# Keys and values of the last cross attention, made in the Kronecker stage instead of beside the attention

## The chip, the cores and the metric

The program is one kernel that runs on one core of one Trainium2 chip. The metric is the device time of one execution, in microseconds (us). The kernel is one launch in which a whole decoder of four layers runs; a profile is one further execution, recorded by the hardware profiler.

## The reference, cut to what matters

The decoder adds twelve sublayers to x (16 batches x 112 rows x 256, float32), three for each layer. Two of the twelve are touched. `ctx_1024` (16 x 375 x 256) is an input, so the keys and values of the last cross attention depend on nothing that the decoder computes.

```python
def _L0_ffn_ref(x, W_up, A_up, B_up, scale_up, bias_up, W_down, A_down, B_down, scale_down, bias_down):
    E = 64; TOP_K = 2
    def kmoe(x_flat, W_router, A, B, scale, bias, d_in1, d_in2, d_out1, d_out2, top_k):
        logits = x_flat @ W_router.T
        vals, idx = jax.lax.top_k(logits, top_k)
        probs = jax.nn.softmax(vals, axis=-1)
        xs = x_flat.reshape(-1, d_in1, d_in2)
        Ag = A[idx]
        Bg = B[idx]
        Y = jnp.einsum('nkoi,nij,nkpj->nkop', Ag, xs, Bg)
        out = jnp.einsum('nkop,nk->nop', Y, probs).reshape(-1, d_out1 * d_out2)
        return out * scale + bias
    x_flat = x.reshape(-1, 32 * 32)
    h = kmoe(x_flat, W_up, A_up, B_up, scale_up, bias_up, 32, 32, 64, 64, 2)
    h = jax.nn.gelu(h, approximate=False)
    y = kmoe(h, W_down, A_down, B_down, scale_down, bias_down, 64, 64, 32, 32, 2)
    return y.reshape(*orig_shape[:-1], 256)

def _L3_xattn_ref(query, key, value, Wq, bq, Wk, bk, Wv, bv, Wo, bo):
    # 16 heads of 16; called with query = layernorm(x), key = value = ctx_1024
    q = split_heads(query @ Wq.T + bq)
    k = split_heads(key @ Wk.T + bk)
    v = split_heads(value @ Wv.T + bv)
    scores = jnp.einsum('bhqd,bhkd->bhqk', q, k) / np.sqrt(16)
    weights = jax.nn.softmax(scores, axis=-1)
    out = jnp.einsum('bhqk,bhkd->bhqd', weights, v)
    return out.transpose(0, 2, 1, 3).reshape(b, -1, 256) @ Wo.T + bo
```

## The kernel before, in words

The program is a list of fourteen stages that run one after the other, each a class with `weights` (what is loaded ahead of it) and `build` (one program for each engine). x stays in SBUF all the time (`core.x`); `core.y` is a second array of that size, used by the stages as they like. Each stage's SP program calls `run.prefetch`, which loads the weights of the stage behind it. There is no planner: the order of the work on each engine is the order of the written calls, and engines wait for each other on semaphores.

**The Kronecker stage** (class L0Kron, lines 1079 to 1609; about 1018 to 1347 us of the span) is the feed-forward sublayer of layer 0. A row of 1024 numbers is a 32 x 32 matrix X, and each row has two experts. After a part with layer norm and router, the stage is a list of turns, ORDER (line 1099), for two chunks of rows (0 and 1): `t_` transposes the expert choice, `a_` and `b_` gather each row's A or B table by a matmul with a one-hot matrix (8 turns), `u` multiplies X from inside (7 turns, 64 matmuls of 32x32 by 64 columns in each), `y` multiplies from outside (7 turns of 32 matmuls), `w` and `f` make the logits of the second router, and `v` and `z` are the same products for the way down. The products of up and down are made of very many small matmuls: 9392 in this stage.

A turn fills two PSUM banks, `even(n) = 2 * (n % RING)` and the next, with RING = 4 (line 1096): all eight banks. VectorE copies the first bank of a turn and ScalarE the second. `banks_free` (line 1450) lets TensorE begin turn n when the copies of turn n - RING are done. In the `y` turns VectorE takes both banks, and ScalarE runs the gelu behind it (line 1386). SP's program is short: `run.prefetch`; the normalised x rows from `core.y` to DRAM (line 1161) and, when they are there, `load(0)` (line 1184), four transfers of the first chunk's rows in the shape that the products need; a wait for the last turn of u0; `load(1)` (line 1186) for the second chunk, into the same tile; and at the end, for each chunk, `store` of the z turns' results and `give_back`, which brings them into `core.y`. Between line 1162 and `give_back`, `core.y` holds nothing that is needed.

**The last cross attention** (class L3Cross, lines 3838 to 4325; about 3106 to 3452 us) has 16 batches of 4 steps, 64 steps; a step is the attention of 4 of the 16 heads of one batch. In step i (n = i // 4, r = i % 4) TensorE makes, in this order: the scores of step i + 1 (line 4207); the transposed scores of step i (4217); a piece of work for other batches that depends on r; the attend matmuls of step i - 1 (4231); for r = 2 the output projection of batch n - 2; and the transposed maxima of step i + 1. The pieces are:

- r = 0: the second half of the keys of batch n + 1 (4188), and its queries (4180);
- r = 1: the first part of the values of batch n + 1 (4194, 8 matmuls);
- r = 2: the second part of the values (4 matmuls), and the transposition of batch n + 2's rows (210);
- r = 3: the spread of the divisors of batch n - 1, and the first half of the keys of batch n + 2.

Between these pieces TensorE waits for VectorE's maxima of step i + 1: three reductions (line 4012) over the score banks, one behind the other; the piece goes behind the first or the second of them and the attend matmuls behind the third. The scores of step i + 1 go into the banks that these leave free. ScalarE takes the exponentials (4128) and copies the attend results (4135); it and VectorE also copy keys, values and queries out of PSUM, with their biases. Keys go into a staging tile, and SP rearranges them by eight transfers for a batch into the layout by heads (line 3920); SP also loads the context (3904), three batches ahead, and rearranges the queries (3927) and results.

Of the kernel before, what the change touches and what calls it, by code (L numbers as in the profile page):

```python
# [12 lines left out]
NB, T, D = 16, 112, 256  # L13
# [1065 lines left out]
class L0Kron:  # L1079
# [16 lines left out]
    RING = 4  # L1096
# [23 lines left out]
    def build(self, core, run):  # L1120
# [21 lines left out]
        by_scalar = [first[name] + t for name, turns in self.ORDER if name[0] in "tabuwv" for t in range(turns)]  # L1142
        norm, lead, folded, rows_out = (core.semaphore(n) for n in ("norm", "lead", "folded", "rows_out"))
# [14 lines left out]
        def _(sp):  # L1158
# [39 lines left out]
        def _(dve):  # L1198
# [47 lines left out]
            def gathered_up(name, t):  # L1246
# [3 lines left out]
                                      ps[:, even(n), 0:4 * CG].rearrange("p (s g) -> p s g", s=4)).then_inc(ve_t.step(n), 1)  # L1250

# [5 lines left out]

            def inner(name, q):
                for t in range(INNER):
                    n, g = first[name] + t, q * CG + 16 * t  # L1260
                    dve.wait_ge(pe_t.sem, pe_t.at(n))
                    nc.vector.tensor_copy(flat[:, g * F:(g + 8) * F], ps[:, even(n), :]).then_inc(ve_t.step(n), 1)

            def outward(name, q):
                for t in range(INNER):
# [3 lines left out]
                                                   in1=self.bias_up.unsqueeze(1).to_broadcast([128, 16, F]), op0=ALU.mult, op1=ALU.add).then_inc(ve_t.step(n), 1)  # L1269

# [79 lines left out]
        def _(act):  # L1350
# [17 lines left out]
            def gathered_up(name, t):  # L1368
# [3 lines left out]
                               ps[:, even(n) + 1, 0:4 * CG].rearrange("p (s g) -> p s g", s=4)).then_inc(ac_t.step(n), 1)  # L1372

# [5 lines left out]

            def inner(name, q):  # L1380
                for t in range(INNER):
                    n, g = first[name] + t, q * CG + 16 * t + 8
                    act.wait_ge(pe_t.sem, pe_t.at(n))
                    nc.scalar.copy(flat[:, g * F:(g + 8) * F], ps[:, even(n) + 1, :]).then_inc(ac_t.step(n), 1)

            def gelu(name, q):
                for t in range(INNER):
                    n, g = first[name] + t, q * CG + 16 * t
                    act.wait_ge(ve_t.sem, ve_t.at(n))
                    nc.scalar.activation(flat[:, g * F:(g + 16) * F], flat[:, g * F:(g + 16) * F], ACT.Gelu).then_inc(ac_h.step("gelu", t), 1)  # L1390

# [41 lines left out]
        def _(ten):  # L1433
# [34 lines left out]

            def gather_up(name, i, w):
                for t in range(GATHER):  # L1470
# [12 lines left out]
                    ins.then_inc(pe_t.step(n), 1)  # L1483

# [22 lines left out]
            def inward(name, q):  # L1507
                table_kept(f"a_up{q}")
                ten.wait_ge(rows_in[q], 4 * DMA)
                for t in range(INNER):  # L1510
# [8 lines left out]
                    ins.then_inc(pe_t.step(n), 1)  # L1519

            def outward(name, q):
                table_kept(f"b_up{q}")
                for t in range(INNER):
# [8 lines left out]
                    ins.then_inc(pe_t.step(n), 1)  # L1532

# [2304 lines left out]
class L3Cross:  # L3838
# [1359 lines left out]
```

## Time and profile before

| | |
|---|---|
| runs | 3683.55, 3632.05 and 3630.74 us; median 3632.05 us |
| profiled execution | 3619.51 us, of which the recorded span is 3617.4 us |
| mean granted TensorE clock in it | 0.937 of full speed |
| TensorE matmul (PE) busy | 3175.0 us (88%), 31280 instructions |
| TensorE weight load (PEld) busy | 2194.3 us (61%), 31280 |
| VectorE (DVE) busy | 1814.9 us (50%), 4553 |
| ScalarE (ACT) busy | 1202.0 us (33%), 2371 |
| GpSimd (POOL) busy | 916.4 us (25%), 754 |
| DMA | 287.32 MB in 173924 packets, a mean of 79 GB/s |

The shares are means over fourteen stages with different limits, so they say little of one stage; the views by stretch further down do. A group of instructions in the profile is named by its line in the kernel, its engine, its operation and its tiles (`ps` is PSUM, `arena` the memory that holds weights). Busy time of PE is from the begin of a matmul to its modelled end, matmuls overlap, and weight loads (PEld) run beside them. "issue" as the releaser of an idle time says that the engine waited for nothing that the profile shows. The granted clock is given as a share of TensorE's full speed.

### The profile page before, as it was taken

The numbers are of one execution on the slowest core, as the hardware profiler recorded it, in microseconds if no ns is written. First come the engines' busy times: TensorE is split into PE (matmuls) and PEld (weight loads), VectorE is DVE, ScalarE is ACT, GpSimd is POOL, SyncE is SP. The second block draws the span as 40 slices with busy tenths as digits, with TensorE's granted clock in tenths as the row PEclk, the third lists the DMA queues.
The fourth block names the chain that finished last, engine by engine and source line by source line (L and its number), as shares of the span: only waits on it lengthen the run. The fifth ranks groups of instructions, "written<-read, shape, count | busy, mean of one in ns | idle before, by whom it ended". The sixth has DMA issues, their size and how long they took to land. (4 is left out here: it accounts for less than half of the span.)

```text
span 3617.4 us, 76977 instructions
## 1 busy us (share of the span) xinstructions
PE 3175.0 (88%) x31280; PEld 2194.3 (61%) x31280; DVE 1814.9 (50%) x4553; ACT 1202.0 (33%) x2371; POOL 916.4 (25%) x754
## 2 busy tenths in 40 slices
PE   8886999999977857879778999699996999899978
PEld 3333555555666854657545555489995886566655
DVE  7887544543233433443576666543334662455543
ACT  1222333333223413222325655322221642244332
POOL 1001533532000000325427877421111110104000
PEclk9998999999989978989889999889998999999989
DMA  4123000001032010534501110278886000212100
GB/s 152 54 66 100 10 9 17 8 8 29 22 55 24 4 41 13 144 119 160 168 23 33 30 30 21 80 285 330 325 333 213 28 14 0 64 47 57 39 8 15
DMA packets 173924, 287.32 MB, mean 79 GB/s; under 512 B 79120, under 2 KB 144197, under 8 KB 164274
## 3 DMA queue, kind: packets, MB, share of 16 engines
q1 hardware_dynamic: 166130, 262.48, 23.3%
q0 software_dynamic: 7488, 20.46, 1.7%
q8 instruction: 228, 3.74, 0.4%
q14 instruction: 78, 0.64, 0.1%
HBM read 244.49 MB, written 28.48 MB: 75 GB/s over the span
## 5 line engine op out<-in xcount | busy, mean ns | idle before, releaser
L2642 PE MATMUL ps<-L_ffn_xsT,arena 128*128 128x128 f32 x2584 | 305.1, 277 | 1.2 <-DVE L_ffn_xsT L2441 1.2
L2642 PEld LDWEIGHTS ps<-L_ffn_xsT,arena 128*128 128x128 f32 x2584 | 297.6, 193 | 3.7 <-DVE L_ffn_xsT L2441 3.6
L161 POOL TENSOR_TENSOR rstd<-nsc,mhalf 112x4 f32<-112x4 f32 (+1 forms) x24 | 40.0, 1668 | 940.3 <-DVE nsc L154 939.4
L820 POOL TENSOR_TENSOR L_xattn_rn<-L_xattn_ss,mhalf 125x16 f32<-125x16 f32 (+1 forms) x64 | 185.7, 2901 | 257.1 <-DVE L_xattn_ss L883 257.1
L3325 POOL TENSOR_TENSOR L_xattn_pT<-L_xattn_pT,L_xattn_keep 125x678 int32<-125x678 int32 x128 | 190.3, 1508 | 72.3 <-ACT L_xattn_pT L3580 72.3
L2540 ACT ACTIVATE L_ffn_silu<-ps,arena 128x128 f32<-128x128 f32 x280 | 102.9, 368 | 268.9 <-PE ps L2642 253.0
L701 PE MATMUL ps<-L_attn_prod,arena 128*32 128x448 f32 (+28 forms) x672 | 158.5, 504 | 27.3 <-DVE L_attn_prod L510 26.9
L2450 DVE SCALAR_TENSOR_TENSOR L_ffn_hT<-ps,arena,L_ffn_silu 128x128 f32<-128x128 f32 x280 | 98.1, 351 | 155.4 <-ACT L_ffn_silu L2540 155.2
L997 PE MATMUL ps<-arena,L_xattn_cT 128*125 128x512 f32 x384 | 166.1, 592 | 0.0
L2319 POOL DMA_INDIRECT L_ffn_rows_out<-L_ffn_ys,L_ffn_dest x78 | 79.7, 1021 | 319.4 <-DVE L_ffn_ys L2459 303.7
L2655 PE MATMUL ps<-arena,L_ffn_hT 128*128 128x256 f32 x646 | 153.2, 381 | 6.0 <-ACT L_ffn_ys L2549 5.9
L1012 PE MATMUL ps<-L_xattn_unit,L_xattn_cn 125*128 125x512 f32 x336 | 147.9, 596 | 3.1 <-ACT L_xattn_qT L929 3.1
L4012 DVE TENSOR_REDUCE L_xattn_low<-ps 112x1 f32<-112x375 f32 (+1 forms) x192 | 117.9, 668 | 32.2 <-PE ps L4207 32.2
L881 DVE TENSOR_REDUCE L_xattn_ss<-L_xattn_sq 125x16 f32<-125x1024 f32 (+1 forms) x64 | 78.1, 1220 | 106.9 <-ACT L_xattn_sq L924 106.9
L2655 PEld LDWEIGHTS ps<-arena,L_ffn_hT 128*128 128x128 f32 x646 | 117.1, 191 | 20.3 <-ACT L_ffn_ys L2549 7.5
L997 PEld LDWEIGHTS ps<-arena,L_xattn_cT 128*125 128x125 f32 x384 | 72.1, 188 | 92.8 <-issue 92.8
L3413 DVE CUSTOM_DVE_ANT_0 y<-ps,y 112x375 f32<-112x375 f32 x256 | 124.5, 542 | 7.6 <-PE ps L3686 7.4
L4128 ACT ACTIVATE L_xattn_pT<-ps 125x672 f32<-125x672 f32 x128 | 86.5, 728 | 115.2 <-PE ps L4217 115.2
L1733 PE MATMUL ps<-arena,L_mlp_hT 128*112 128x256 f32 x512 | 117.9, 383 | 0.0
L924 ACT ACTIVATE L_xattn_sq<-ps 125x1024 f32<-125x1024 f32 (+1 forms) x64 | 65.5, 1024 | 154.8 <-PE ps L997 154.8
L3580 ACT ACTIVATE L_xattn_pT<-ps 125x672 f32<-125x672 f32 x128 | 86.2, 726 | 88.3 <-PE ps L3696 88.3
L1012 PEld LDWEIGHTS ps<-L_xattn_unit,L_xattn_cn 125*128 125x128 f32 x336 | 62.7, 190 | 78.7 <-issue 73.7
(585 smaller groups left out, 6849.4 us busy)
## 6 DMA issues: line engine op xcount, KB each, us to landing
arena<-in_L_ffn_up SPq DMA_DIRECT2D x35, 2056.0 KB, 8.1
arena<-in_L_ffn_down SPq DMA_DIRECT2D x35, 1152.0 KB, 8.5
L_xattn_ctxT<-in_ctxT SPq DMA_DIRECT2D x48, 375.0 KB, 3.6
arena<-in_L_ffn_up SPq DMA_DIRECT2D x43, 384.0 KB, 4.7
L_attn_a<-L_attn_skew SPq DMA_DIRECT2D x16, 784.0 KB, 5.2
L_xattn_ctx<-in_ctx SPq DMA_DIRECT2D x30, 375.0 KB
arena<-L_xattn_kp SPq DMA_DIRECT2D x64, 93.8 KB, 3.3
L_xattn_mask<-in_mask SPq DMA_DIRECT2D x32, 164.1 KB, 8.6
```

What stands on the lines that cost most here:

```text
L701: nc.tensor.matmul(by_batch(ps[32 * cg:32 * cg + 32, g % 2, 0:N4])[:, :, t0:T], self.scale[:, w:w + 32], prod[:, at, :, t0:T], start=(odd ...
L820: nc.gpsimd.tensor_tensor(rn[0:r, i], ss[0:r, i], core.mhalf[0:r, 0:H], ALU.pow).then_inc(po_r.step("root", i), 1)
L997: ins = nc.tensor.matmul(ps[0:height(i), bank(i) + b, :], lhs, w[:, k, cols], start=(k == 0), stop=(k == KD - 1))
L1012: ins = nc.tensor.matmul(ps[:, 4 + 2 * m + b, :], cn[:, t, m * 128:(m + 1) * 128], unit[:, W + t, b * 512:(b + 1) * 512], start=(s == 0), ...
L1733: nc.tensor.matmul(ps[0:T, 4 + u, 0:D], hT[:, i, u * T:(u + 1) * T], self.w2[:, i, :], start=(i == 0), stop=False)
L2450: ins = nc.vector.scalar_tensor_tensor(out=h, in0=value, scalar=self.bias(i % WU, HM + m), in1=silu[:, b % 2], op0=ALU.add, op1=ALU.mult)
L2540: ins = nc.scalar.activation(silu[:, b % 2], src, ACT.Silu, bias=self.bias(i % WU, m))
L2642: ins = nc.tensor.matmul(ps[:, 2 + b % 4, half * TS:(half + 1) * TS], self.up(i % WU, k, half * HM + m), xsT[:, i % 2, k], start=(k == 0), ...
L2655: ins = nc.tensor.matmul(ps[:, 6 + i % 2, 0:D], hT[:, i % HR, m], self.down(i % WD, m), start=(m == 0), stop=(m == HM - 1))
L3325: nc.gpsimd.tensor_tensor(p, p, keep[:, n % 2].unsqueeze(1).to_broadcast([SP_, 2, ST * TP]), ALU.mult).then_inc(po_e.step("kept", half), 1)
L3413: nc.vector.tensor_tensor_reduce(masked[:, h], ps[0:T, 4 * g + h, 0:S], drop[:, n % 2], -1.0, 3e38, ALU.add, ALU.min, low[:, i % 2, h * Z: ...
L4012: nc.vector.tensor_reduce(heads(low[:, i % 2])[:, h:h + w, 0:1], ps[0:T, b:b + w, 0:S], AX.X, ALU.max, negate=True).then_inc(ve_m.step("ma ...
```

## The change

The keys and values of L3Cross are made in L0Kron, written to two scratch tensors in DRAM (`context_keys`, `context_values`), and loaded from there in L3Cross.

In L0Kron, RING becomes 3, so that PSUM banks 6 and 7 are free for the new work. A batch is four units: keys' first half (k0, bank 6), keys' second half (k1, bank 7), the values' first part (v0, bank 6) and second part (v1, bank 7). ScalarE copies k0 and v0 into staging tiles and VectorE k1 and v1. BESIDE says how many units follow each turn of u0, b_up0, y0, a_up1, u1, b_up1 and y1: 64 in all. The weights, two context buffers and one staging buffer each for keys and values lie in `core.y`. SP loads the weights and two contexts behind `load(0)`, stores the keys and values of three batches before its wait for u0's end, and those of the other thirteen behind `load(1)`; each batch's stores are followed by the load of the context two batches on.

In L3Cross the matmuls of the keys and values and the copies out of PSUM go away, and so do the loads of the context and of these weights. SP's `keys` rearranges from DRAM instead of from the staging tile, a transfer for each batch's values is loaded three batches ahead, and one ScalarE copy for a batch (in r = 1) brings it into the layout by heads.

```diff
@@ L0Kron @@
-    RING = 4
+    RING = 3
+    BESIDE = {"u0": 2, "b_up0": 1, "y0": 1, "a_up1": 1, "u1": 2, "b_up1": 1, "y1": 1}
...
+        spare = core.y[:, :, :].rearrange("p n d -> p (n d)")
+        wkv = spare[:, 0:KD * 2 * D].rearrange("p (k n) -> p k n", k=KD)
+        ctxT = spare[:, KD * 2 * D:KD * 2 * (D + S)].rearrange("p (b n) -> p b n", b=2)
+        at_k = KD * 2 * (D + S)
+        kp, vp = spare[:, at_k:at_k + KD * S], spare[0:SP_, at_k + KD * S:at_k + KD * S + ST * D]
...
+        beside, units = {}, 0
+        for name, turns in self.ORDER:
+            for t in range(turns):
+                beside[first[name] + t] = range(units, min(units + self.BESIDE.get(name, 0), 4 * NB))
+                units = beside[first[name] + t].stop
...
 SP:
+            def context(n):
+                sp.dma_start(ctxT[:, n % 2].rearrange("p (k s) -> p k s", k=KD), d["ctxT"][n].rearrange("(k p) s -> p k s", p=128)).then_inc(ctx_in[n % 2], DMA)
+            def context_out(n):
+                sp.wait_ge(ac_k.sem, ac_k.at(n, "k0"))
+                sp.wait_ge(ve_k.sem, ve_k.at(n, "k1"))
+                sp.dma_start(core.context_keys[n], kp).then_inc(k_out, DMA)
+                sp.wait_ge(ac_k.sem, ac_k.at(n, "v0"))
+                sp.wait_ge(ve_k.sem, ve_k.at(n, "v1"))
+                sp.dma_start(core.context_values[n], vp).then_inc(v_out, DMA)
+                if n + 2 < NB:
+                    context(n + 2)
             load(0)
+            sp.dma_start(wkv, rows(d["L3_xattn_Wkv_mixed"])).then_inc(kv_in, DMA)
+            sp.dma_start(bk[:, :], d["L3_xattn_bk_mixed"]).then_inc(kv_in, DMA)
+            context(0)
+            context(1)
+            for n in range(3):
+                context_out(n)
             sp.wait_ge(pe_t.sem, pe_t.at(first["u0"] + INNER - 1))
             load(1)
+            for n in range(3, NB):
+                context_out(n)
+            sp.wait_ge(k_out, NB * DMA)
+            sp.wait_ge(v_out, NB * DMA)
...
 VectorE, called behind the copy of each turn of gathered_up, inner and outward (ScalarE's is alike, with k0 and v0, and is called behind gathered_up, inner and gelu):
+            def context(n):
+                for unit in beside[n]:
+                    b, part = unit // 4, unit % 4
+                    if part == 1:
+                        dve.wait_ge(pe_k.sem, pe_k.at(b, "k1"))
+                        dve.wait_ge(kv_in, 2 * DMA)
+                        if b:
+                            dve.wait_ge(k_out, b * DMA)
+                        nc.vector.tensor_scalar(kp[:, S:2 * S], ps[:, 7, 0:S], bk[:, 1:2], None, ALU.add).then_inc(ve_k.step("k1"), 1)
+                    elif part == 3:
+                        dve.wait_ge(pe_k.sem, pe_k.at(b, "v1"))
+                        if b:
+                            dve.wait_ge(v_out, b * DMA)
+                        nc.vector.tensor_copy(vp[:, 2 * D:3 * D], ps[0:SP_, 7, 0:D]).then_inc(ve_k.step("v1"), 1)
...
 TensorE, called behind each turn of gather_up, inward and outward:
+            def context(n):
+                for unit in beside[n]:
+                    b, part = unit // 4, unit % 4
+                    if part < 2:
+                        if part == 0:
+                            ten.wait_ge(ctx_in[b % 2], (b // 2 + 1) * DMA)
+                            if b == 0:
+                                ten.wait_ge(kv_in, 2 * DMA)
+                            else:
+                                ten.wait_ge(ac_k.sem, ac_k.at(b - 1, "v0"))
+                        elif b:
+                            ten.wait_ge(ve_k.sem, ve_k.at(b - 1, "v1"))
+                        for k in range(KD):
+                            ins = nc.tensor.matmul(ps[:, 6 + part, 0:S], wkv[:, k, part * 128:(part + 1) * 128], ctxT[:, b % 2, k * S:(k + 1) * S], start=(k == 0), stop=(k == KD - 1))
+                        ins.then_inc(pe_k.step(("k0", "k1")[part]), 1)
+                    else:
+                        if part == 2:
+                            ten.wait_ge(ac_k.sem, ac_k.at(b, "k0"))
+                        else:
+                            ten.wait_ge(ve_k.sem, ve_k.at(b, "k1"))
+                        for s in ((0, 1), (2,))[part - 2]:
+                            for k in range(KD):
+                                ins = nc.tensor.matmul(ps[0:SP_, 4 + part, s % 2 * D:(s % 2 + 1) * D], ctxT[:, b % 2, k * S + s * SP_:k * S + (s + 1) * SP_], wkv[:, k, D:2 * D],
+                                                       start=(k == 0), stop=(k == KD - 1))
+                        ins.then_inc(pe_k.step(("v0", "v1")[part - 2]), 1)
...
@@ L3Cross @@
-        self.wkv = a.load(rows(d[n + "Wkv_mixed"]), 128, KD, 2 * D)
...
 SP:
-                sp.dma_start(ctxT[:, n % 3].rearrange("p (k s) -> p k s", k=KD), d["ctxT"][n].rearrange("(k p) s -> p k s", p=128)).then_inc(loaded[n % 3], DMA)
+                sp.dma_start(vp[:, n % 3], core.context_values[n]).then_inc(v_in[n % 3], DMA)
...
-                    sp.dma_start(in_heads(kT[:, n % 2], h), of_rows(kp[:, n % 2].rearrange("p (k s) -> p k s", k=KD), h)).then_inc(k_in[n % 2], DMA)
+                    sp.dma_start(in_heads(kT[:, n % 2], h), of_rows(core.context_keys[n].rearrange("p (k s) -> p k s", k=KD), h)).then_inc(k_in[n % 2], DMA)
...
 ScalarE:
                 if r == 1 and n + 1 < NB:
-                    values(n + 1, 0, 4 * g)
-                if r == 2:
-                    if n + 1 < NB:
-                        values(n + 1, 1, 4 * g)
...
+                    values(n + 1)
...
 TensorE:
                 if r == 0 and n + 1 < NB:
-                    keys(n + 1, 1, a)
                     ten.wait_ge(ve_m.sem, ve_m.at(i + 1, "max", 1))
                     queries(n + 1, b)
-                if r == 1 and n + 1 < NB:
-                    values(n + 1, 0, a)
...
-                        values(n + 1, 1, a)
...
-                    if n + 2 < NB:
-                        ten.wait_ge(ve_m.sem, ve_m.at(i + 1, "max", 1))
-                        keys(n + 2, 0, b)
```

## Rows read from the trace of the kernel before

**Rows 1.** Windows, the two stages: stretch, length, busy us (instructions) by engine, clock, DMA share, GB/s.

```profile
1018.00:1347.00 329.00, 244.27 (x9392) 225.01 (x9392) 130.26 (x255) 100.47 (x133) 2.27 (x1) 0.84 0.22 31
3123.00:3440.00 317.00, 293.73 (x4109) 202.89 (x4101) 176.01 (x356) 131.16 (x262) 45.06 (x38) 0.97 0.19 54
```

**Rows 2.** Windows, Kronecker stage: u0, b_up0, y0, a_up1, then u1, b_up1, y1.

```profile
1070.70:1094.20 23.50, 15.38 (x896) 14.30 (x896) 4.17 (x7) 3.54 (x7) 0.00 (x0) 0.93 0.02 4
1094.20:1114.20 20.00, 11.86 (x582) 10.33 (x577) 8.42 (x10) 8.29 (x11) 0.00 (x0) 0.83 1.10 96
1114.20:1129.10 14.90, 14.89 (x456) 14.73 (x462) 7.70 (x6) 6.99 (x7) 0.00 (x0) 0.89 0.02 4
1129.10:1142.60 13.50, 8.75 (x518) 7.57 (x516) 7.26 (x8) 7.53 (x9) 0.00 (x0) 0.83 0.02 5
...
1158.80:1183.30 24.50, 16.54 (x901) 15.30 (x897) 4.43 (x7) 3.77 (x7) 0.00 (x0) 0.86 0.02 5
1183.30:1200.20 16.90, 10.18 (x580) 8.90 (x580) 11.01 (x29) 9.07 (x11) 0.00 (x0) 1.00 0.01 4
1200.20:1214.20 14.00, 13.72 (x470) 13.55 (x468) 8.33 (x7) 7.57 (x8) 0.00 (x0) 1.00 0.02 5
```

**Rows 3.** Timeline, PE in u0: start us, us, line, tiles, count [idle before <- releaser].

```profile
1086.36 2.01 PE L1518 MATMUL ps<-arena 32*32 32x64 f32 x127 [1.15 <-issue]
1089.69 2.02 PE L1518 MATMUL ps<-arena 32*32 32x64 f32 x128 [1.32 <-issue]
```

**Rows 4.** DMA queues in the stretch of u0: packets, MB, share of 16 engines.

```profile
q8 instruction: 6, 0.10, 1.6%
```

**Rows 5.** Timeline, PE in the cross attention: units of keys and values, and what follows.

```profile
3400.60 1.13 PE L4194 MATMUL ps<-arena,L_xattn_ctxT 128*125 128x256 f32 x4
3401.56 0.36 PE L210 MATMUL ps<-ident,L_xattn_xn 112*128 112x112 f32 x2
...
3411.01 1.53 PE L4188 MATMUL ps<-L_xattn_ctxT,arena 128*128 128x375 f32 x4
...
3412.38 1.04 PE L4180 MATMUL ps<-L_xattn_xT,arena 128*128 128x112 f32 x8
...
3415.88 1.99 PE L4194 MATMUL ps<-arena,L_xattn_ctxT 128*125 128x256 f32 x8
...
3417.80 0.78 PE L4231 MATMUL ps<-L_xattn_pT,arena 125*32 125x112 f32 x24
```

**Rows 6.** Timeline, PE: the score matmuls that begin the steps.

```profile
3404.20 0.90 PE L4207 MATMUL ps<-arena,L_xattn_q 32*112 32x375 f32 x8
...
3409.38 0.90 PE L4207 MATMUL ps<-arena,L_xattn_q 32*112 32x375 f32 x8
...
3414.31 0.90 PE L4207 MATMUL ps<-arena,L_xattn_q 32*112 32x375 f32 x8
...
3418.76 0.90 PE L4207 MATMUL ps<-arena,L_xattn_q 32*112 32x375 f32 x8
...
3423.93 0.90 PE L4207 MATMUL ps<-arena,L_xattn_q 32*112 32x375 f32 x8
...
3428.34 1.59 PE L4207 MATMUL ps<-arena,L_xattn_q 32*112 32x375 f32 x8
...
3433.59 1.61 PE L4207 MATMUL ps<-arena,L_xattn_q 32*112 32x375 f32 x8
```

**Rows 7.** Timeline, the attend matmuls' weight load in r=2, and VectorE's reductions in r=1.

```profile
3401.89 0.54 PEld L4231 LDWEIGHTS ps<-L_xattn_pT,arena 125*32 125x32 f32 x24 [0.19 <-DVE L_xattn_low L4012]
...
3415.28 1.85 DVE L4012 TENSOR_REDUCE L_xattn_low<-ps 112x1 f32<-112x375 f32 x3 [0.59 <-PE ps L4207]
```

**Rows 8.** Windows, five microseconds of the last batches of the cross attention.

```profile
3430.00:3435.00 5.00, 4.23 (x61) 2.89 (x61) 2.11 (x4) 1.60 (x3) 0.00 (x0) 0.50 0.01 1
```

**Rows 9.** DMA issues: tensors, engine, operation, count, KB each, us from issue to landing.

```profile
L_xattn_ctxT<-in_ctxT SPq DMA_DIRECT2D x48, 375.0 KB, 3.6
...
L_ffn_x_rows<-y SPq DMA_DIRECT2D x1, 1792.0 KB, 7.9
```

More of the change, by code:

```diff
@@ L1467, in turned, with context @@
                 ins.then_inc(pe_t.step(n), 1)
+            def context(n):
+                for unit in beside[n]:
+                    b, part = unit // 4, unit % 4
+                    if part < 2:
+                        if part == 0:
+                            ten.wait_ge(ctx_in[b % 2], (b // 2 + 1) * DMA)
[18 more added lines that the diff above has]
+                        ins.then_inc(pe_k.step(("v0", "v1")[part - 2]), 1)
             def gather_up(name, i, w):
@@ L1519, in inward @@
                     ins.then_inc(pe_t.step(n), 1)
+                    context(n)
             def outward(name, q):
@@ L1532, in outward @@
                     ins.then_inc(pe_t.step(n), 1)
+                    context(n)
             def sums(name, q):
@@ L3935, in results @@
                     sp.dma_start(of_rows(op[:, n % 2].rearrange("p (k t) -> p k t", k=KD), h), in_heads(o[:, n % 2], h)).then_inc(o_in[n % 2], DMA)
+            keys(0)
             for n in range(3):
-                context(n)
-            keys(0)
+                values(n)
             queries(0)
@@ L3949, in _ @@
                 if n + 3 < NB:
-                    context(n + 3)
+                    values(n + 3)
             results(NB - 1)
@@ L4105, in turned, with values @@
                 nc.scalar.copy(xT[:, n % 2], ps[:, bank, 0:KD * T]).then_inc(ac_x.step("xT"), 1)
-            def keys(n, bank):
-                act.wait_ge(pe_k.sem, pe_k.at(n, "k", 0))
-                if n >= 2:
-                    act.wait_ge(k_in[n % 2], n // 2 * HQ * DMA)
-                nc.scalar.activation(kp[:, n % 2, 0:S], ps[:, bank, 0:S], ACT.Identity, bias=self.bk[:, 0:1]).then_inc(ac_k.step("k0"), 1)
-            def values(n, part, bank):
-                if n < 2 and part == 0:
+            def values(n):
+                if n < 2:
                     act.wait_ge(zeroed, 8 if n else 5)
-                act.wait_ge(pe_v.sem, pe_v.at(n, "v", part))
-                if n >= 3 and part == 0:
+                act.wait_ge(v_in[n % 3], (n // 3 + 1) * DMA)
+                if n >= 3:
                     act.wait_ge(pe_p.sem, pe_p.at(NQ * (n - 3) + NQ - 1, "pv"))
-                first, w = n % 3 * ST + 2 * part, 2 - part
-                to = v[:, first:first + w, :].rearrange("p s (h z) -> p (s h) z", z=Z)[:, :, 1:1 + HD]
-                nc.scalar.copy(to, ps[0:SP_, bank, 0:w * D].rearrange("p (h e) -> p h e", e=HD)).then_inc(ac_v.step("v", part), 1)
+                to = v[:, n % 3 * ST:(n % 3 + 1) * ST, :].rearrange("p s (h z) -> p (s h) z", z=Z)[:, :, 1:1 + HD]
+                nc.scalar.copy(to, vp[:, n % 3].rearrange("p (h e) -> p h e", e=HD)).then_inc(ac_v.step("v"), 1)
             def exps(i, g):
@@ L4146, in _ @@
             act.wait_ge(run.arrived, run.loads)
-            keys(0, 2)
-            values(0, 0, 4)
-            values(0, 1, 5)
             turned(1, 6)
-            keys(1, 4)
+            values(0)
             for i in range(STEPS):
@@ L4182, in queries @@
                 ins.then_inc(pe_q.step("q"), 1)
-            def keys(n, m, bank):
-                if m == 0:
-                    ten.wait_ge(loaded[n % 3], (n // 3 + 1) * DMA)
-                for b in range(KD):
-                    ins = nc.tensor.matmul(ps[:, bank, 0:S], self.wkv[:, b, m * 128:(m + 1) * 128], ctxT[:, n % 3, b * S:(b + 1) * S], start=(b == 0), stop=(b == KD - 1))
-                ins.then_inc(pe_k.step("k", m), 1)
-            def values(n, part, bank):
-                for s in range(2 * part, min(2 * part + 2, ST)):
-                    for b in range(KD):
-                        ins = nc.tensor.matmul(ps[0:SP_, bank, s % 2 * D:(s % 2 + 1) * D], ctxT[:, n % 3, b * S + s * SP_:b * S + (s + 1) * SP_], self.wkv[:, b, D:2 * D],
-                                               start=(b == 0), stop=(b == KD - 1))
-                ins.then_inc(pe_v.step("v", part), 1)
             def scores(i, g):
```

90 lines of the change are left out of this document (42 added, 48 removed).

## The prediction, made before the changed kernel was run

> **What bounds the kernel now.** The change moves TensorE work from one stage to another, so I read both stages by windows first. The Kronecker stage (1018 to 1347 us) has PE busy 244 of 329 us, the last cross attention (3123 to 3440 us) 294 of 317 us [rows 1]. By that share the first has room and the second has none; the next views say whether this is true.
>
> The Kronecker stage by stretches, each one group of its turns: in u0, b_up0, a_up1, u1 and b_up1 PE is busy 15.4 of 23.5, 11.9 of 20.0, 8.75 of 13.5, 16.5 of 24.5 and 10.2 of 16.9 us, so 35.9 us are idle; in the outward products y0 and y1 it is busy all the time, 14.9 of 14.9 and 13.7 of 14.0 us [rows 2]. 
>
> In the cross attention a batch is four steps. The starts of the score matmuls are 5.18, 4.93, 4.45 and 5.17 us apart (steps after r=2, 3, 0 and 1 of the loop, called r=3, 0, 1, 2 by what they do): 19.73 us for a batch [rows 6]. VectorE's three maximum reductions take 1.85 us and begin 0.97 us after the scores; the attend matmuls wait for them [rows 7]. So no step is shorter than about 3.8 us, whatever PE has left to do.
>
> **What the change costs in the Kronecker stage.** Each batch brings four units. A keys unit occupies PE 1.37 us (3411.01 to the next matmul at 3412.38), the first values unit 1.92 us (3415.88 to 3417.80), the second 0.96 us (3400.60 to 3401.56) [rows 5]: 2 x 1.37 + 1.92 + 0.96 = 5.62 us, and 90 us for 16 batches. The units fall so: 14 in u0, 8 in b_up0, 7 in y0, 8 in a_up1, 14 in u1, 8 in b_up1, 5 in y1.
> - If every gap is filled, 90 - 36 = 54 us remain; if none is, 90. With one or two units a block takes PE over 4 us in every stretch, more than the 3.33 of a block's arrival, so I take 54.
> - A new wait. SP issues batch 3's key store behind the second load of x rows (1167), whose transfers fill the b_up0 stretch (DMA share 1.10 there, 0.02 in its neighbours [rows 2]); I take 18 of its 20 us. The store lands between 3.6 us (375 KB loaded) and 7.9 us (1792 KB stored) later [rows 9], nearer the first by its 375 KB: 22 us after u0's last matmul. ScalarE's copy of batch 4's first keys, behind the third turn of b_up0, waits for it, and with it every later table copy in ScalarE's order; VectorE's copy of the other half likewise. PE gets to the values of batch 4 after t_up1, five gathers and units of 2.7 + 5.6 us, partly in gaps: 16 to 18 us. Cost 5 us, between 0 and 10.
> - Weights and two contexts (1.3 MB) go out before u0, next to program blocks of a_up0: 1.5 us (0 to 4). A ring of three bank pairs in place of four lets PE run one turn less ahead while VectorE picks experts or adds the residual: 1.5 us (0 to 4).
> - The clock. Granted shares of 0.83 to 0.93 in u0, b_up0, y0, a_up1 and u1 [rows 2] come with the gaps; filled, PE should hold the upper level longer: -4 us (0 to -8).
> - Covered: 64 more copies on ScalarE and VectorE (busy 3.5 and 4.2 of 23.5 us in u0 [rows 2]); 50 more DMA issues on SP, where only the second x load, used two products later, and the stores of z0 queue behind them. If that cover were gone, the x load would be late in u1.
>
> Sum: 54 + 5 + 1.5 + 1.5 - 4 = 58 us, between 46 and 72.
>
> **What it gives in the cross attention.** 90 us of PE work leave, but only what stood behind the reductions counts.
> - r=2 loses its second values unit; its attend matmuls already waited for VectorE by 0.19 us [rows 7]. Gain 0.
> - r=3 without its keys unit is in the trace: for the last batches it took 4.41 us (3423.93 to 3428.34) against 5.18 [rows 6]. Gain 0.77, in 14 batches.
> - r=1: the attend matmuls began at 3417.80; the reductions ended at 3415.28 + 1.85 = 3417.13 [rows 5, 7]. Gain 0.65, in 15 batches.
> - r=0 keeps the queries, which need the second reduction and then 1 us: about 4.1 us in place of 4.93; gain 0.8 (0 to 1.37), in 15 batches.
> - So 10.8 + 9.8 + 12 = 32.6 us. The lead-in without batch 0's own keys and values gives 2 us more (0 to 5); the wait behind the prefetched weights of the next stage in batch 1 swallows 2.
> - PE gets idler, and the clock may answer. After the r=3 step just named it fell to 0.50 for a window in which PE was busy 4.23 of 5 us, and the next step took 5.25 us [rows 6, 8]. I take 5 us for a few such falls (0 to 28).
> - The loads of values replace those of the context, size for size, and one ScalarE copy replaces two: 0.
>
> Sum: -32.6 - 2 + 2 + 5 = -28 us, between -36 and 0.
>
> **Net** +58 - 28 = +30 us. The profiled execution took 3619.5 us (span 3617.4), so 3649.5 for one like it; the median of the runs, 3632, lies 12.5 us above it, so the forecast is 3662.
>
> **A rule that speaks differently.** The Trainium skill, "Runtime: NRT & Kernel Launch", section "Instruction fetch mechanics", says that instructions come in blocks of 256, that the sequencer fetches the next block while it executes the current one, and that the cost of a block's border is mostly hidden. The trace agrees with the block (0.10 MB in 6 packets [rows 4]) and not with the hiding: gaps of 1.15 and 1.32 us stand between bursts [rows 3]. By the rule the gaps would be something else, and there would be less to fill.
>
> **Rivals.**
> - The cross attention is bound by PE, as its busy share of 93% says [rows 1]; all 90 us come back: 58 - 90 = -32, 3600 us. Against it: r=2's wait and the 4.41 us step. Chance 0.10. The Trainium skill, "Perfetto Trace Analysis", section "Identifying the Most-Contended Engine", calls matmul busy time a bad measure and takes weight loads: 203 of 317 us here, 225 of 329 in the Kronecker stage [rows 1], so by it the change carries work to the fuller place; the intervals agree.
> - The gaps are a dispatch time of the many small matmuls and can't be filled: 90 + 4 - 28 = +66, 3698 us. For it: the regular spacing. Against it: y0 shows no gaps with the same instructions, only longer ones [rows 2]. Chance 0.10.
> - The clock falls again and again in the cross attention: half of its 64 steps at 5.25 in place of 4.36 us are 28 us, so the gain is gone: +58, 3690 us. Chance 0.13.
> - Slower by over 2%: the single buffer of keys and values makes every batch wait for the store before it, in u0 and u1, where two units a turn leave two turns (about 10 us) between a copy and the next write. It decides once store and copy take longer than that; at 4 us for each of 16 batches +64 on top, 3726 us. Against it: 375 KB land in 3.6 us [rows 9]. Chance 0.05.
> - That the moved work isn't done there can't be: each engine's order is written out.
>
> **Numbers.** Forecast 0.60, rivals 0.10, 0.10, 0.13, 0.05, and 0.02 for a gain over 2% that I see no way to. The bounds of the terms reach from +10 (46 - 36) to +65 or so; with the clock and dispatch rivals inside, and some 6 us of spread of the runs below, the range is 3634 to 3698 and leaves out 0.17. A change of under 2% (73 us) is about what a measurement of this kernel can't tell from none: faster 0.02, within 0.91, slower 0.07 (the stores, and a part of the dispatch case).
>
> **What would show it.** In the Kronecker stage: u0 near 34 us, y0 near 23, y1 near 20, a wait of PE for ScalarE's keys in b_up0 that ends with a DMA, and no "issue" gaps in u0. In the cross attention: r=1 at 3.8, r=0 at 4.1, r=3 at 4.4, r=2 still 5.2 us, PE waiting for the reductions in each. I am wrong if r=2 shrinks, if the Kronecker stage grows by under 46 us, or if its "issue" gaps stay.

## The result, and the profile after

The changed kernel takes 3668.04 us (median of 10 runs, 3661.96 to 3673.35); the kernel before took 3629.16 us, median of 10 as well. One of these ten, 3683.55 us, fell in a slower state and is left out of the ratio, which is 1.0118, 95% interval [1.0103, 1.0133]: 1.2% slower, inside the two per cent and near the forecast of 3662. The profiled execution took 3671.47 us, span 3669.7.

In the two traces I measured each stage from its first matmul to the first of the next stage. The Kronecker stage went from 344.0 to 409.6 us (+65.6; forecast +58, 46 to 72), the last cross attention from 352.4 to 332.9 (-19.5; forecast -28, -36 to 0). These two make +46.1 of the 52.3 us between the spans; 5.2 lie ahead of the Kronecker stage, where the instructions are the same.

The windows of the changed kernel by the same stretches as [rows 2] (u0, b_up0, y0, a_up1, u1, b_up1, y1):

```profile
1075.74:1110.15 34.41, 34.41 (x965) 26.76 (x965) 7.94 (x13) 8.16 (x14) 0.00 (x0) 0.95 0.34 97
1112.15:1143.70 31.55, 22.40 (x556) 15.02 (x552) 9.36 (x12) 10.38 (x14) 0.00 (x0) 0.84 0.91 121
1143.70:1168.10 24.40, 24.40 (x485) 19.81 (x484) 10.87 (x11) 8.63 (x10) 0.00 (x0) 1.00 0.30 89
1168.10:1188.00 19.90, 19.90 (x557) 13.59 (x556) 9.46 (x12) 10.56 (x13) 0.00 (x0) 1.00 0.37 112
1204.20:1237.50 33.30, 33.30 (x972) 25.96 (x968) 8.83 (x15) 7.84 (x14) 0.00 (x0) 1.00 0.35 104
1238.20:1258.00 19.80, 19.80 (x553) 13.53 (x552) 12.78 (x32) 11.00 (x14) 0.00 (x0) 1.00 0.42 127
1259.90:1280.70 20.80, 20.80 (x484) 17.62 (x482) 9.60 (x10) 8.40 (x10) 0.00 (x0) 1.00 0.15 49
```

PE is busy all of the time in six of the seven: the 36 us of gaps in [rows 2] are used up, and in these stretches the granted clock is 1.00 from y0 on. b_up0 alone is idle for 9 us. Its timeline (start, length, engine, line, operation, tiles, count, idle before and what released it; "SPq" rows are SP issuing transfers):

```profile
1107.56 16.87 SPq L1185 DMA_DIRECT2D arena<-L_ffn_x_rows  x4
...
1124.52 4.12 SPq L1208 DMA_DIRECT2D L_ffn_context_keys<-y  x1
...
1132.02 0.57 ACT L1447 ACTIVATE y<-ps,L_ffn_bk 128x375 f32<-128x375 f32 x1 [12.84 <-DMA L_ffn_context_keys<-y]
...
1132.65 3.78 PE L1567 MATMUL ps<-y 128*125 128x256 f32 x8 [8.51 <-ACT y L1447]
...
1136.35 1.43 PE L1583 MATMUL ps<-L_ffn_hot,arena 64*32 64x112 f32 x64
```

This is the wait that the prediction named: SP is 17 us over issuing the x rows, batch 3's key store goes out behind them at 1124.52 and lands just before 1132, ScalarE's copy of the next keys waits for it, and PE's values of batch 4 for that copy. Behind the wait the same matmuls run at the lower of the two clock levels: 3.78 us for eight where 1.99 is usual [rows 5].

A batch of the cross attention in the changed kernel, PE's timeline:

```profile
3263.26 0.90 PE L4271 MATMUL ps<-arena,L_xattn_q 32*112 32x375 f32 x8
...
3266.18 0.78 PE L4295 MATMUL ps<-L_xattn_pT,arena 125*32 125x112 f32 x24 [1.38 <-DVE L_xattn_low L4107]
...
3267.14 0.90 PE L4271 MATMUL ps<-arena,L_xattn_q 32*112 32x375 f32 x8
...
3270.01 0.78 PE L4295 MATMUL ps<-L_xattn_pT,arena 125*32 125x112 f32 x24 [0.42 <-DVE L_xattn_low L4107]
...
3272.31 0.90 PE L4271 MATMUL ps<-arena,L_xattn_q 32*112 32x375 f32 x8
...
3275.75 0.78 PE L4295 MATMUL ps<-L_xattn_pT,arena 125*32 125x112 f32 x24 [0.61 <-DVE L_xattn_low L4107]
...
3276.71 1.11 PE L4271 MATMUL ps<-arena,L_xattn_q 32*112 32x375 f32 x8
...
3281.82 0.90 PE L4271 MATMUL ps<-arena,L_xattn_q 32*112 32x375 f32 x8
```

The scores (L4271) begin 3.88, 5.17, 4.40 and 5.11 us apart, against 4.45, 5.17, 5.18 and 4.93 before [rows 6], and in the first three steps the attend matmuls (L4295) now wait for the reductions. In the last step, r=0, it is the queries in front of them that wait, as in this line of a later batch, where the step takes 4.08 us:

```profile
3335.09 1.12 PE L4258 MATMUL ps<-L_xattn_xT,arena 128*128 128x112 f32 x8 [0.42 <-DVE L_xattn_low L4107]
```

It takes 4.08 us in a third of the batches. In the batch shown first it begins with 1.11 us for score matmuls that take 0.90, at the lower clock level, and PE has no gap in it. The windows of the whole stage show the clock over all of it, first before, then after:

```profile
3106.00:3452.00 346.00, 310.80 (x4256) 214.54 (x4256) 190.44 (x387) 136.46 (x273) 58.01 (x50) 0.96 0.19 54
```

```profile
3178.00:3510.00 332.00, 242.24 (x3945) 173.30 (x3946) 182.66 (x376) 125.84 (x242) 57.39 (x50) 0.87 0.20 57
```

The granted clock fell from 0.96 to 0.87 while PE's busy share fell from 90% to 73%; the idle lead-in below is a part of both. And the stage begins later than forecast, by the timeline of its lead-in:

```profile
3182.29 1.25 SPq L4007 DMA_DIRECT2D L_xattn_vp<-L_ffn_context_values  x3
...
3185.94 2.50 SPq L4028 DMA_DIRECT2D L_xattn_q<-L_xattn_qp  x4
...
3197.57 1.61 PE L4271 MATMUL ps<-arena,L_xattn_q 32*112 32x375 f32 x8 [8.18 <-DMA L_xattn_q<-L_xattn_qp]
```

The rearranged queries, issued at 3185.94 behind the values of three batches, are there only at 3197.5. From the first transposition to the first scores it is 19.1 us, before 14.9.

### The profile page after: what moved, and what is told of

The parts are those of the page before. It is cut to its first block and busy times, and to the rows that moved or that the text cites. A ratio compares the mean times of both kernels' runs of the same rounds, so it can differ in the third digit from the quotient of the medians.

```text
span 3669.7 us, 77077 instructions
## 1 busy us (share of the span) xinstructions
PE 3195.9 (87%) x31280; PEld 2206.5 (60%) x31280; DVE 1825.3 (50%) x4569; ACT 1209.5 (33%) x2371; POOL 915.9 (25%) x754
## 5 line engine op out<-in xcount | busy, mean ns | idle before, releaser
L2760 PEld LDWEIGHTS ps<-arena,L_ffn_hT 128*128 128x128 f32 x646 | 117.3, 191 | 19.5 <-ACT L_ffn_ys L2654 6.7
L924 ACT ACTIVATE L_xattn_sq<-ps 125x1024 f32<-125x1024 f32 (+1 forms) x64 | 65.6, 1024 | 156.3 <-PE ps L997 156.3
```

Of the source, the lines that this page charges most:

```text
L2760: ins = nc.tensor.matmul(ps[:, 6 + i % 2, 0:D], hT[:, i % HR, m], self.down(i % WD, m), start=(m == 0), stop=(m == HM - 1))
```

## The experiments

Times of a stretch are from the first matmul of a turn group to that of the next. The runs e1 and e4 to e8 were made once. There a difference under some 3 us for the Kronecker stage is no evidence: that of the kernel before took 344.0 and, unchanged in e3, 345.5 us. The cross attention of the changed kernel moves more: it took 332.9 us and, unchanged in e4, 325.6 us.

**The ring alone** (e1; kernel before, RING 3):

```diff
-    RING = 4
+    RING = 3
```

> The kernel before with three pairs of PSUM banks in the Kronecker stage in place of four, nothing else. Theory: the smaller ring costs little, 1.5 us in the prediction (0 to 4), and shows in the gathers of the down half, where the changed kernel's a_dn0 and b_dn0 took 1.1 and 0.8 us longer; the stage from its first matmul to that of the next stage goes from 344 to 345 to 347 us. Rival: the ring is a main cost of the stage, 8 us or more of the 65.6 us that the stage grew by, and then the gathers and the products of both halves grow, y0 and y1 among them.

The stage took 343.3 us. The smaller ring costs nothing that can be seen in the whole stage; b_dn0 took 8.8 us as in the changed kernel (8.0 before), and other stretches are shorter by as much.

**The two halves of the change, each alone** (e2 and e3). In the first, L3Cross is that of before; in the second, L0Kron is, and

```diff
-    ... of_rows(core.context_keys[n].rearrange("p (k s) -> p k s", k=KD), h)
+    ... of_rows(d["ctxT"][n].rearrange("(k p) s -> p k s", p=128), h)
-    sp.dma_start(vp[:, n % 3], core.context_values[n])
+    sp.dma_start(vp[:, n % 3].rearrange("p (s d) -> p s d", s=ST), d["ctx"][n].rearrange("(s p) d -> p s d", p=SP_))
```

> The Kronecker stage of the changed kernel with the last cross attention of the kernel before, which makes its keys and values once more: what the Kronecker stage pays alone. Theory (the two parts are independent, what the trace of the changed kernel shows for the stage is the whole price): 62 to 68 us slower than before, ratio about 1.018, with the cross attention at its old 350 us. Rival (part of the cost of the stage is not of the stage, or the two parts share something): under 55 or over 75 us.

> The last cross attention of the changed kernel with the Kronecker stage of before: what stands in for keys and values is the context itself, loaded from the inputs in the same shapes and sizes, so their projection is left out. Theory (a part of the gain lies behind VectorE's reductions, the rest goes to clock falls and the lead-in): 16 to 20 us faster, ratio about 0.995, steps of 3.88, 5.17, 4.40 and 4.08 us at the upper clock level, and stretches at the lower. Rival (cross attention bound by PE): 80 to 90 us faster.

Measured: 1.0191 [1.0168, 1.0215] and 0.9933 [0.9911, 0.9954], +69 and -24 us. Together +45 us, where both at once gave a ratio of 1.0118, 43 us: the parts add, within intervals of some 8 us for each. The Kronecker stage alone took 412.7 us, the cross attention alone 333.3, as in the changed kernel. That all 90 us of moved PE work would come back (the rival) is out.

**The x rows later** (e4; changed kernel):

```diff
-            for n in range(3):
+            for n in range(5):
                 context_out(n)
             sp.wait_ge(pe_t.sem, pe_t.at(first["u0"] + INNER - 1))
             load(1)
-            for n in range(3, NB):
+            for n in range(5, NB):
                 context_out(n)
```

> The changed kernel with the second load of x rows put behind the stores of five batches in SP's order, where it stood behind three. Theory: the wait of 8.5 us of PE in b_up0 was SP's 16.9 us over that load, with batch 3's key store behind it; it goes, b_up0 shrinks from 31.6 us to 20 to 22, the load lands before u1, and the stage is 9 to 12 us shorter than the changed kernel's (the matmuls behind the wait also ran at the lower clock level). Rival (the store itself is slow, or the load is now late): b_up0 stays over 27 us, or u1 begins later by a wait for the x rows.

b_up0 shrank to 19.85 us as expected, and y0 grew from 24.4 to 32.0; the stage took 408.1, so almost nothing was won. The timeline in y0:

```profile
1124.71 17.23 SPq L1185 DMA_DIRECT2D arena<-L_ffn_x_rows  x4
...
1142.38 3.58 SPq L1208 DMA_DIRECT2D L_ffn_context_keys<-y  x1
...
1149.41 0.57 ACT L1447 ACTIVATE y<-ps,L_ffn_bk 128x375 f32<-128x375 f32 x1 [9.62 <-DMA L_ffn_context_keys<-y]
...
1150.04 3.78 PE L1567 MATMUL ps<-y 128*125 128x256 f32 x8 [5.72 <-ACT y L1447]
```

The same chain, one stretch later, with batch 5's keys. The cause of the wait is confirmed; that it would go by moving the load was wrong: the store that stands behind 17 us of issuing is late again.

**Few units, in two places** (e5 and e6; three batches, 12 units; cross attention of before):

```diff
-    BESIDE = {"u0": 2, "b_up0": 1, "y0": 1, "a_up1": 1, "u1": 2, "b_up1": 1, "y1": 1}
+    BESIDE, MADE = {"u0": 1, "u1": 1}, 3        # e5;  {"y0": 1, "y1": 1}, 3 in e6
```

> The Kronecker stage makes keys and values of three batches only (12 units, 16.9 us of PE by the units' durations in the trace of before), one behind each turn of u0 and the first five of u1; the cross attention is that of before. Theory (the gaps are PE waiting for its next block of instructions, and a unit of 1.0 to 1.9 us goes into a gap of 1.3 us): u0 goes from 23.4 to 24 to 26 us and u1 from 24.4 to 25 to 27; the 12 units cost 2 to 5 us. Rival (a gap belongs to the number of small matmuls and stays): u0 and u1 grow by the whole 16.9 us, with gaps as before.

> The same 12 units behind the turns of y0 and the first five of y1, where PE has no gaps; the cross attention is that of before. Theory: no room, y0 goes from 14.8 to 24 to 25 us and y1 from 13.7 to 20 to 21, together 16 to 18 us. Rival (the units run beside the small products by the overlap of matmul and weight load, or TensorE's small tiles leave room): under 10 us.

In e5, u0 took 29.5 us and u1 27.3 (23.4 and 24.4 before); in e6, y0 took 25.5 and y1 22.5 (14.8 and 13.7). So 12 units cost 9.0 us in the products with gaps (I expected 2 to 5) and 19.5 in those without (16 to 18). The gaps can be filled, and the rival (they belong to the number of matmuls) is out; but u0 came out 3.5 us over the upper end of what I expected. PE's timeline in e5's u0 shows a part of the reason:

```profile
1075.17 2.01 PE L1621 MATMUL ps<-arena 32*32 32x64 f32 x128
1077.11 1.53 PE L1558 MATMUL ps<-y 128*128 128x375 f32 x4
1078.57 2.40 PE L1621 MATMUL ps<-arena 32*32 32x64 f32 x128
...
1090.08 0.92 PE L1621 MATMUL ps<-arena 32*32 32x64 f32 x49
1092.46 1.33 PE L1621 MATMUL ps<-arena 32*32 32x64 f32 x79 [1.46 <-issue]
```

At first a turn and its unit take 3.4 us without a gap, as forecast. At 1092 a gap of 1.46 us is back, inside a turn. It ends 1.45 us behind the landing, at 1091.01, of a packet of the instruction queue; the first batch's values store and a context load had been issued at 1086.6 and 1086.9, and whether they delayed that packet these runs don't show. With two units a turn, as in the changed kernel, no gap is left. Both stages also grew by more than these stretches, to 364.0 and 371.5 us, and what the rest is (8 to 11 us, in small pieces over the stage) these runs don't show.

**Queries first** (e7; changed kernel):

```diff
             keys(0)
+            queries(0)
             for n in range(3):
                 values(n)
-            queries(0)
```

> The changed kernel with the rearrangement of the first queries ahead of the loads of three batches' values in SP's order of the cross attention, where it stood behind them. Theory: the scores of step 0 waited 8.2 us for the queries, which landed 11.6 us after their issue because 1.1 MB of values went ahead of them; now they land 4 us after their issue and the lead-in (first transposition to first scores) goes from 19.1 us to 11 to 14, and step 0 of the attention waits for nothing new, as batch 0's values are used only by the first attend matmuls. Rival (the keys, loaded from DRAM, are what is late): the lead-in stays over 17 us.

```profile
3180.32 2.49 SPq L4028 DMA_DIRECT2D L_xattn_q<-L_xattn_qp  x4
3182.85 1.25 SPq L4007 DMA_DIRECT2D L_xattn_vp<-L_ffn_context_values  x3
...
3184.38 1.61 PE L4271 MATMUL ps<-arena,L_xattn_q 32*112 32x375 f32 x8 [0.62 <-ACT L_xattn_xT L4198]
...
3190.64 0.89 ACT L4207 COPY arena<-L_xattn_vp 125x768 f32<-125x768 f32 x1 [6.43 <-DMA L_xattn_vp<-L_ffn_context_values]
```

The first scores come 4 us after the issue and wait for another engine; the lead-in is 11.6 us in place of 19.1. The values in front of the queries were the cause. A part of the gain goes back, which I had not expected: ScalarE's copy of the first values, and its exponentials behind it, now wait for the values, and the second step takes 5.84 us in place of 4.52.

**Unread matmuls against the clock's falls** (e8; changed kernel), in TensorE's loop:

```diff
+                if r in (1, 2) and n + 1 < NB:
+                    for _ in range((4, 2)[r - 1]):
+                        nc.tensor.matmul(ps[0:SP_, a, 0:D], self.wq[:, 0, 0:SP_], self.wq[:, 0, :], start=True, stop=True)
```

and two into bank b behind the spread of r=3.

> The changed kernel with matmuls whose result nobody reads (128 x 125 by 256 columns, 0.24 us each) in TensorE's waits for the reductions: four in r=1, two in r=2, two in r=3. Theory (the falls of the clock come of PE's idle time behind the reductions, and cost some 12 us of the cross attention): falls become rare, steps stay 3.88, 5.17, 4.40 and 4.08 us, and the stage is 8 to 12 us shorter. Rival (the falls have another cause, or the steps of 4.8 to 5.1 us have): the falls stay and the stage is as long or longer by the added 1.9 us a batch, 30 us.

The windows of the stage:

```profile
3190.00:3510.00 320.00, 275.72 (x4164) 195.84 (x4162) 172.90 (x359) 125.90 (x240) 48.51 (x42) 0.95 0.21 57
```

The clock is back at 0.95 and r=0 is 4.08 us in nearly every batch, so PE's idle time makes the falls. But my expectation had the size of a matmul wrong: a call is two records and takes 0.48 us, so the four of r=1 overran its wait of 1.38 us (step 4.45 in place of 3.88) and the two of r=3 theirs of 0.61 (4.78 in place of 4.40). The stage took 334.1 us, no shorter.

**Three mends in one kernel** (e9; changed kernel; the x rows in four parts, the queries first, unread matmuls that fit: two in r=1 and r=2, one in r=3):

```diff
-            load(1)
             for n in range(3, NB):
                 context_out(n)
+                if n < 7:
+                    load(1, (n - 3,))
```

> The changed kernel with three mends in three places: the second load of x rows issued in its four parts, one behind the stores of each of batches 3 to 6; the first queries ahead of the values in the cross attention; and matmuls whose result nobody reads, sized to the waits (a call is two matmul records, 0.48 us): two in r=1 and r=2, one in r=3. Theory: b_up0 19 to 21 and y0 24 to 25 us, with no wait of PE for a key copy, so the stage is 8 to 11 us shorter than the changed kernel's 409.6; the lead-in 7 us shorter; steps at 3.88, 5.17, 4.40 and 4.08 us with few falls of the clock, 5 to 10 us. In all 20 to 27 us under the changed kernel, 3641 to 3648, still 0.4 to 0.7% slower than before. Rival for the load: four issues of 4.2 us each delay four stores and the wait is spread, not gone: b_up0 and y0 together over 50 us. Rival for the clock: two unread matmuls in a step don't hold it, and the falls stay.

Ratio to the kernel before 1.0056 [1.0038, 1.0074]. b_up0 took 20.3 us and y0 25.1, and no wait of PE for a key copy is left; the stage took 402.8, 6.8 us shorter where I expected 8 to 11. The cross attention took 313.3 us, 39.1 less than before. Its steps are 3.83, 5.17, 4.40 and 4.08 us in all but a few, at this clock:

```profile
3180.00:3490.00 310.00, 267.62 (x4097) 184.78 (x4097) 176.83 (x374) 130.80 (x248) 49.78 (x42) 0.95 0.21 59
```

From the third scores to the last it is 269.8 us, in the changed kernel's trace 281.4: the falls had cost some 11.6 there. How many there are changes from execution to execution: with the same code the stretch took 275.9 us in e4. With them and the lead-in mended the change still loses: 59 us in the one stage for 39 in the other.

**The keys alone** (e10; 32 units, none in y0 and y1; the values made in the cross attention as before):

```diff
+    BESIDE = {"u0": 7, "b_up0": 8, "a_up1": 4, "u1": 7, "b_up1": 6}     # so many turns with one unit of keys
```

> A smaller form of the change: the Kronecker stage makes the keys alone (32 units of 1.4 us, one behind a turn, in u0, b_up0, a_up1, u1 and b_up1 and none in y0 and y1; two staging buffers; the second load of x rows behind the stores of seven batches), and the cross attention makes the values as before. Theory (only work that stands behind the reductions is worth moving, and the keys of r=3 and r=0 are most of it): the Kronecker stage grows by 0.4 to 0.9 us a unit, 13 to 28, the cross attention loses 0.8 us in r=3 and in r=0 of each batch and 2 us of lead-in, 22 to 28 in all: between 10 us faster and 5 slower than before. Rival (32 units cost their whole PE time of 45 us, or the clock takes the gain): 15 us or more slower.

Ratio 1.0012 [0.9996, 1.0027]. The Kronecker stage took 369.6 us (+25.6, 0.8 a unit), the cross attention 333.7 (-18.7). I expected 22 to 28 us from the cross attention; the clock fell again, and r=0 took 5.0 to 5.2 us in six batches. Half of the work gives about as much there as all of it did (-19.5), for less than half of the price.

**The keys alone, the values cut to fit the waits** (e11):

```diff
+        PIECES = (((0, 0, D), (2, 0, D // 2)), ((1, 0, D),), ((2, D // 2, D),))    # rows, columns made in r=1, r=2, r=3
```

> The keys-only form with the values of the cross attention cut into three pieces that fit the waits: in r=1 the first 125 rows and half of the columns of the last 125 (six records, 1.4 us), in r=2 the second 125 rows (1.0 us), in r=3 the other half (0.5 us); the second context is loaded ahead of the first queries; two units go from a_up1 to b_up1. Theory (work that fits the wait for the reductions is free and holds the clock): steps of 3.83 to 3.9, 5.17, 4.40 and 4.08 us with few falls, so the cross attention takes 312 to 318 us and the Kronecker stage 365 to 370, in all 8 to 15 us faster than before, ratio 0.996 to 0.998. Rival (ScalarE's smaller copies or the wait for them, one step later, are late): r=2 or r=0 grow and the stage stays over 325 us, no difference to before.

Ratio 0.9980 [0.9968, 0.9991], 3624.05 us against 3633.10 in the same rounds: the only version whose interval lies under 1, by 0.2%. That is little: between two sets of rounds the kernel before itself went from 3633.10 to 3623.53 us. The cross attention took 320.1 us (312 to 318 expected), its steps 4.02, 5.17, 4.40 and 4.08; the Kronecker stage took 378.7, 9 us more than I expected at the most. A part of that stands in y0, where the x rows now load:

```profile
1124.52 14.55 SPq L1185 DMA_DIRECT2D arena<-L_ffn_x_rows  x4
1125.34 5.93 PE L1611 MATMUL ps<-arena,L_ffn_h 64*64 64x64 f32 x194
1135.01 9.16 PE L1611 MATMUL ps<-arena,L_ffn_h 64*64 64x64 f32 x254 [3.75 <-issue]
```

PE is idle for 3.75 us and no engine is named as the releaser, in a product that had no gap before [rows 2]. In e10, where the load runs in y0 as well, the gap is 3.47 us.

**The x rows in parts, there too** (e12; the edit of e9 in that kernel, three batches' stores ahead of the parts in place of seven ahead of the whole load):

> The form before this one (keys only, values in three pieces) with the second load of x rows in its four parts, one behind the key store of each of batches 3 to 6, so that it runs in b_up0 and not in y0. Theory (the gap of 3.75 us in y0, where a block of TensorE's program lasts longer than in any gather, came of the load's 1.8 MB in front of the next block of the program): no gap over 1 us in y0, which goes from 18.8 to 13 to 15.5 us, b_up0 21 to 24 us, the stage 2 to 7 us shorter than its 378.7. Rival (the gap is a thing of y0's place in the program): y0 keeps it, and only b_up0 gets longer.

The expectation failed where it was aimed: y0 took 18.8 us as without the parts, and b_up0 25.3 (21 to 24 expected). The stage took 374.0 us, 4.8 shorter, as forecast in size, but the gain is a_up1's, 14.7 us in place of 19.6; why, no run shows. The ratio is 0.9994 [0.9981, 1.0007], and its interval overlaps that of the version without the parts.

```profile
1129.06 1.73 PE L1545 MATMUL ps<-y 128*128 128x375 f32 x4 [2.18 <-DMA y<-in_ctxT]
...
1130.51 1.74 SPq L1185 DMA_DIRECT2D arena<-L_ffn_x_rows  x1
1130.71 7.25 PE L1612 MATMUL ps<-arena,L_ffn_h 64*64 64x64 f32 x194
1140.45 9.17 PE L1612 MATMUL ps<-arena,L_ffn_h 64*64 64x64 f32 x254 [2.48 <-issue]
```

The last part goes out as y0 begins, and a gap of 2.48 us is left; the parts ahead of it delayed the contexts, for which PE now waits. That the load is what holds the program back is likely, but not settled. For it: the kernel before and e5, which have no units in y0 either and load in b_up0, show no gap in y0 (14.8 and 15.0 us); and by the packet records of the traces the last packet of the instruction queue ahead of the gap's end took 1.84 us in e11, 1.71 in e10 and 1.68 here, where those in u0 of the kernel before took 0.92 to 1.17. But no run of the keys-only form kept the load wholly out of y0.

## Why the prediction was right, and where its steps were not

The forecast of the change was +30 us, and 1.2% are 43; the two stages grew by 46.1 in the traces. Both parts missed the same way, by 7.6 and 8.5 us, within their ranges. Inside the cross attention two misses of 6 us each cancelled by luck.

- **Gaps filled, 54 us.** Right. The seven stretches, t_dn0 with them, grew by 61.7 us. The wait in b_up0 and the slow clock behind it are 11.3 of these (31.6 us, and 20.3 with the load in parts). The other 50.4 answer to 54 less 4 for the clock, which the runs don't separate. u0, y0 and y1 were forecast at 34, 23 and 20 us and took 34.4, 24.4 and 20.8; no "issue" gap is left in u0. That the gaps were waits for the program, the prediction read from their spacing; the packet records of the trace before bear it out: each of the six gaps in u0 ends 1.2 to 1.6 us behind the landing of a packet of 16384 bytes on the instruction queue. For the gap that ends at 1089.69 the packet ran from 1087.51 to 1088.46.
- **The wait behind the second load, 5 us.** Mechanism, place and releaser right, the size not: 8.5 us of wait and the matmuls behind it at the lower clock, 11.3 in all, over the upper bound of 10. The forecast had the store landing 22 us after u0's end and PE there at 16 to 18; it landed at 24.5, PE was there at 16.6, and the slow clock behind the wait was not in the sum.
- **Loads ahead of u0 and the ring, 1.5 us each.** Nothing that can be told: a_up0 took 19.2 us, and 19.7 and 17.9 with the code of before (the kernel before and e3); the ring is e1.
- **Steps of the cross attention, -32.6 us.** Right, one by one: r=1 was forecast at 3.8 us and is 3.88, r=2 still 5.2 and is 5.17, r=3 at 4.4 and is 4.40, r=0 at 4.1 and is 4.08 where the clock holds.
- **Falls of the clock, 5 us.** The right mechanism, mis-sized: some 11.6 us by e9 in the trace of the changed kernel, and 1.9 us behind the last scores; in e4, with the same code for this stage, 6.1. That PE's idle time makes them, four runs show: with work in the waits (e8, e9, e11, e12) r=0 takes at most 4.30 us from the fourth batch on, without it (the changed kernel, e3, e4, e7) up to 5.35.
- **Lead-in, -2 us, and the prefetch, +2 us.** Both steps failed. I dropped PE's own work from the lead-in and wrote "size for size" of the loads, and missed their place: before, the contexts were issued ahead of the keys, now the values stand between keys and queries in SP's order, and the lead-in grew by 4.3 us. The step that waits behind the prefetched weights was forecast to swallow 2 us and shrank by 4.1, from 13.4 to 9.3. So the first came out 6.3 us too low and the second 6.1 too high, and the sum hides both.
- **The rest.** 3.9 of the 65.6 us lie in the router part, a_up0 and the half of the stage without units, where unchanged code also moves from run to run (b_dn1 took 12.5 us in the kernel before and 13.9 in e3).
- **The range.** Its upper bound is mis-added: the terms reach +72 us (72 and 0), not +65.

Of the rivals, that of the clock came closest, with about 40% of its price in the profiled execution; PE-bound attention, gaps that can't be filled, and stores that gate every batch are refuted by e3, by u0 and e5, and by the absence of any second wait of PE for a copy of keys or values.

The Trainium skill ("Runtime: NRT & Kernel Launch", "Instruction fetch mechanics") has the next block of instructions fetched while the current one runs. Six stretches with PE busy throughout agree with it for blocks that last longer than 3.3 us; the gaps of [rows 3], and that of 3.75 us in e11 behind 5.9 us of matmuls, do not.

## What to carry to other kernels

Work is worth moving only as far as it stands on the path where it is now: count what remains of the step when it is gone (here VectorE's reductions), and expect the emptier engine to lose clock. A place with idle time takes only units that fit its gaps; after that each costs its full length. Read the queue of every transfer that moves: one load of 1.8 MB in small pieces kept SP issuing for 17 us, and the store behind it became a wait of PE of 8.5 us; the queries issued behind 1.1 MB of values became one of 8.2 us.

## What the runs showed that I had not expected

- Matmuls that nobody reads made a stage faster: with 2.4 us of them in a batch (and the lead-in mended) the stage's granted clock rose from 0.87 to 0.95, and the stretch from the third scores to the last fell from 281.4 us, or 275.9 in e4, to 269.8.
- Moving a load that blocks SP moved the wait, 8.5 us in b_up0 and 5.7 in y0, and the stage became 1.5 us shorter.
- A gap of 3.75 us, with no engine as its releaser, while the x rows were loading, behind 5.9 us of matmuls; PE had no gap there before.
